# First cross-attention: value products of undivided weights, with VectorE multiplying by turned reciprocals, and the mask conversion on GpSimd

## The chip, the core and the metric

The kernel runs on one core of a Trainium2 chip as one launch. The metric is device time in microseconds (us), the median of the runs. Five engines work from queues of their own and meet only at semaphores: TensorE (PE in the profile; PEld is its weight load), VectorE (DVE), ScalarE (ACT), GpSimd (POOL) and SyncE (SP), which here only issues DMAs. An instruction starts when the one before it on its engine lets it and its semaphores have counted far enough. Matmul results land in PSUM (8 banks of 512 floats in each of 128 partitions), everything else lives in SBUF.

## The reference

The program is a two-layer decoder on 64 batch elements of 128 x 128. Six blocks follow one another, each adding to x: self-attention, cross-attention and feed-forward of layer 0, then the same three of layer 1. The change is in the second block alone:

```python
def _L0_xattn_ref(query, key_in, value, group_prob, mask, ...):     # query = layernorm(x), key_in = value = ctx
    H = 16                                                          # heads of 8
    q, k, v = split(query @ wq_k + wq_b), split(key_in @ wk_k + wk_b), split(value @ wv_k + wv_b)
    logits = einsum('bhqd,bhkd->bhqk', q, k) / sqrt(dh)
    logits = logits + (1.0 - mask)[:, None] * -1000000000.0
    attn = softmax(logits, axis=-1)                                 # 128 queries x 77 keys per head
    attn = attn * group_prob[:, None, :, :]
    out = einsum('bhqk,bhkd->bhqd', attn, v)
    return merge_heads(out) @ wo_k + wo_b
```

The division of the softmax can be made on the weights (128 x 77 per head) or, since it is one number per query and head, on the value products (128 x 8 per head).

## The kernel before

`l0_cross` works on quads of four batch elements; 16 quads go through. `n` (0 to 3) is the element in its quad; one score tile holds one element: 128 queries x 16 heads x 77 keys = 128x1232. For each element TensorE writes masks and scores into four PSUM banks (`scores`, L1209 and L1213), VectorE takes the maximum per head and subtracts it into `score` (`maximum` L1480, `subtract` L1486), ScalarE takes the exponential in place (`exp` L1347), VectorE sums (`denominators` L1492) and inverts (`reciprocals` L1498), GpSimd multiplies by the gate (`gates` L1412) and then by the reciprocal (`weights` L1419), TensorE turns the result in two halves (`turn_weights` L1225), ScalarE copies it out (`turned` L1354) and TensorE forms the value products in PSUM bank PV (`values` L1238). When a quad's four elements are done, ScalarE copies PV to `yT` (`outputs_copy` L1359), TensorE projects (`project` L1246, L1249) and VectorE adds to x (`residual` L1503).

The scores have one set of four banks, so `scores(n + 1)` waits for `subtract(n)`. One more bank, MISC, serves in turn the turned input (`turn_input` L1168, copied by `input_copy` L1327), the values (`values_in` L1195, copied by `values_copy` L1471), the projection, the queries (`queries` L1177, copied by L1333), the turned context and the keys.

The order on each engine is written out by hand in a function `segment(c, h, p, l)`, run once per quad: `c` is the current quad, `p` the one before it, `h` the next, `l` the one after that. There are four such functions, for TensorE, ScalarE, GpSimd and VectorE; the quads 1 to 13 have all four roles present, and the last two segments drain. In VectorE's segment the scores of elements 1, 2 and 3 of `c` and of element 0 of `h` are treated, and the mask conversion of `l` (`masks` L1465, int32 to fp16) stands between `maximum(c, 3)` and `residual(p)`. In TensorE's, the end of `p` comes first (three halves of `values`), then `values_in(h)`.

Of the kernel before, what the change touches and what calls it, by code (L numbers as in the profile page):

```python
# [1100 lines left out]
def l0_cross(core, psum, inp):  # L1101
# [10 lines left out]
    with ExitStack() as ctx:  # L1112
        outer, core.ctx = core.ctx, ctx
        sem = sems(core, "x0", "xn xnT_ps xnT q_ps qT ctxT_ps ctxT kT_ps kexp v_ps v neg s_ps max sub exp sum rden gated "
                               "weighted pT_ps pT pv_ps yT o_ps x_out stats mean ve rstd shift",
                   "ctx_in0 ctx_in1 gate_in0 gate_in1 mask_in0 mask_in1 blank")
# [13 lines left out]
        gated = sb("gated", [P, 2, H * NCTX])  # L1130
        mx, den, rden = sb("mx", [P, 2, H]), sb("den", [P, 2, H]), sb("rden", [P, 2, H])
        pT = sb("pT", [P, 2, J, 4 * P])
# [30 lines left out]
        def _(pe):  # L1163
# [27 lines left out]

            def values_in(q):
                pe.wait_ge(sem["xnT"], q.at + UNIT)
                for b in range(QUAD):
                    ins = pe.matmul(psum[0:NCTX, MISC, b * C:(b + 1) * C], ctxT[:, b * NCTX:(b + 1) * NCTX],  # L1195
                                    core.w["l0x_v"][:], start=True, stop=True)
                ins.then_inc(sem["v_ps"], UNIT)
# [19 lines left out]
            def turn_weights(q, n, half, before):  # L1217
                if half == 0:
                    pe.wait_ge(sem["weighted"], q.at + UB * (n + 1))
                if n or half or before:  # L1220
                    pe.wait_ge(sem["pT"], q.at + UB * n + 2 * half)
                for j in (2 * half, 2 * half + 1):
                    for g in range(4):
                        at = (4 * g + j) * NCTX
                        ins = pe.transpose(psum[0:NCTX, TURN + j % 2, g * P:(g + 1) * P], gated[:, n % 2, at:at + NCTX],  # L1225
                                           core.ident)
                    ins.then_inc(sem["pT_ps"], 1)
# [25 lines left out]
            def segment(c, h, p, l):  # L1253
                if p:
                    values(p, 2, 1)
                    values(p, 3, 0)
                    values(p, 3, 1)
                if h:
                    values_in(h)
                if c:  # L1260
                    turn_weights(c, 0, 0, p)
                    scores(c, 3, p)
                if p:
                    project(p, h)
                if c:
                    turn_weights(c, 0, 1, p)
                    values(c, 0, 0)
# [38 lines left out]
        def _(act):  # L1306
# [48 lines left out]

            def outputs_copy(q):
                act.wait_ge(sem["pv_ps"], q.at + UNIT)
                act.wait_ge(sem["o_ps"], q.at)
                act.copy(yT[:], psum[:, PV, :]).then_inc(sem["yT"], UNIT)  # L1359

            def segment(c, h, p, l):
# [12 lines left out]
                if l:  # L1374
                    normalise(l, (0, 1))
                if c:
                    exp(c, 1)
                if p:
                    outputs_copy(p)
                if c:  # L1380
                    turned(c, 0, (0, 1), p)
                    exp(c, 2)
                    turned(c, 0, (2, 3), p)
# [21 lines left out]
        def _(pool):  # L1405
# [8 lines left out]

            def weights(q, n):
                pool.wait_ge(sem["gated"], q.at + UB * (n + 1))
                pool.wait_ge(sem["rden"], q.at + UB * (n + 1))
                g = heads(gated[:, n % 2, :])
                pool.tensor_tensor(g, g, bc(rden[:, n % 2, :], 2, NCTX), ALU.mult).then_inc(sem["weighted"], UB)  # L1419

# [11 lines left out]
            def segment(c, h, p, l):  # L1432
                if p:
                    weights(p, 0)
                    for n in range(1, QUAD):
                        gates(p, n, True)
                        weights(p, n)
                if l:
                    roots(l, c)
                if c:  # L1440
                    gates(c, 0, p)

            roots(Quad(1, 0), None)
# [4 lines left out]
        def _(dve):  # L1448
            def statistics(q, c):
# [9 lines left out]
                ins.then_inc(sem["mean"], UNIT)  # L1459

            def masks(q, c):
                dve.wait_ge(sem[f"mask_in{q.s}"], arrived(q, 4))
                if c:
                    dve.wait_ge(sem["s_ps"], c.at + UNIT)
                dve.tensor_scalar(neg[q.s][:], mask[q.s][:], -1.0, FAR_UNIT, ALU.add, ALU.mult).then_inc(sem["neg"], UNIT)  # L1465

# [27 lines left out]
            def reciprocals(q, n, before):  # L1494
                dve.wait_ge(sem["sum"], q.at + UB * (n + 1))
                if n >= 2 or before:
                    dve.wait_ge(sem["weighted"], q.at + UB * (n - 1))
                dve.reciprocal(rden[:, n % 2, :], den[:, n % 2, :]).then_inc(sem["rden"], UB)  # L1498

# [5 lines left out]
            def segment(c, h, p, l):  # L1505
                if l:
                    statistics(l, c)
                if c:
                    maximum(c, 1)
                    subtract(c, 1, p)  # L1510
                    denominators(c, 0)
                    reciprocals(c, 0, p)
                    maximum(c, 2)
                    subtract(c, 2, p)
# [3 lines left out]
                if c:  # L1518
                    reciprocals(c, 1, p)
                    maximum(c, 3)  # L1520
                if l:
                    masks(l, c)
                if p:
# [14 lines left out]
            dve.memset(v[0][:], 0.0).then_inc(sem["blank"], 1)  # L1538
            masks(first, None)
            dve.wait_ge(sem["blank"], 2)  # L1540
# [1729 lines left out]
```

## Time and profile before

| | us |
|---|---|
| three timed runs | 2290.86, 2292.15, 2293.18 |
| their median | 2292.15 |
| span of the profiled execution (first to last instruction) | 2295.1 |
| first cross-attention within it | about 421 to 842 |

The profiled execution has no time of its own on record beside this span; the span is 2.95 us above the median of the timed runs. Busy shares of the span: PE 79%, DVE 75%, ACT 65%, POOL 53%. These are averages over six blocks with different limits; what counts for the change is the stretch from 421 to 842 us, and in it the order of events within one segment. The timeline gives, for each instruction, its start, its duration, and in brackets how long its engine stood idle before it and what ended that.

### The profile page before, as it was taken

The page shows a single profiled execution, that of the slowest core. Times are in us where ns is not written, and L with a number is a line of the kernel's source. Part 1 is how long each engine was busy: PE and PEld are TensorE (multiplying, and loading weights), DVE is VectorE, ACT ScalarE, POOL GpSimd, SP SyncE. Part 2 cuts the span into 40 slices and gives each one's busy share as a digit, 9 for nine tenths or more (in the row PEclk, how much of TensorE's full clock was granted, in tenths as well). Part 3 has the DMA queues.
Part 4 walks back from the last instruction along what each step waited for, and adds up shares of the span by engine and source line. Part 5 has one row for each costly group of instructions (what it writes and reads, how often), then busy time and mean ns, then how long its engine had stood idle before and what let it go on. Part 6 is the DMA issues. An engine that isn't in the chain of part 4 may idle for free. (4 is left out here: it accounts for less than half of the span.)

```text
span 2295.1 us, 51130 instructions
## 1 busy us (share of the span) xinstructions
PE 1817.0 (79%) x16165; PEld 1329.8 (58%) x16174; DVE 1722.4 (75%) x4051; ACT 1494.8 (65%) x2635; POOL 1210.7 (53%) x1170
## 2 busy tenths in 40 slices
PE   2777777699999953444478579999968999999998
PEld 2565665366666641222246457777745777777776
DVE  4899997488888859999867458888846665666653
ACT  1788888477777745555468567787725666666665
POOL 2566666388888856878768358888840000000000
PEclk8799999699999975555589789999989999999999
DMA  5000000111101020000000000000000000000000
GB/s 144 1 1 0 0 0 2 31 24 33 22 22 33 15 85 27 0 0 0 1 1 0 12 7 9 5 8 5 1 1 1 10 9 7 3 9 9 9 9 10
DMA packets 63116, 32.46 MB, mean 14 GB/s; under 512 B 27737, under 2 KB 59569, under 8 KB 63025
## 3 DMA queue, kind: packets, MB, share of 16 engines
q1 hardware_dynamic: 60576, 30.42, 4.9%
q10 hardware_dynamic: 2448, 0.90, 0.2%
q8 instruction: 47, 0.77, 0.1%
q14 instruction: 45, 0.36, 0.1%
HBM read 27.12 MB, written 4.19 MB: 14 GB/s over the span
## 5 line engine op out<-in xcount | busy, mean ns | idle before, releaser
L3188 DVE SCALAR_TENSOR_TENSOR m_z<-psum,bias_col,m_hb 128x304 f32<-128x304 f32 x256 | 135.0, 532 | 145.1 <-ACT m_hb L3033 137.9
L182 POOL TENSOR_SCALAR mln_ve<-mln_mv 128x4 f32<-128x4 f32 x16 | 3.8, 236 | 432.2 <-DVE mln_mv L160 432.2
L3033 ACT ACTIVATE m_hb<-psum,bias_col 128x304 f32<-128x304 f32 x256 | 131.3, 513 | 140.3 <-PE psum L2929 137.4
L2932 PE MATMUL psum<-m_xt,w_gate 128*128 128x304 f32 x512 | 174.3, 422 | 7.6 <-DVE m_z L3188 7.2
L1412 POOL TENSOR_TENSOR x_gated<-x_score,x_gate 128x1232 f32<-128x1232 f32 x64 | 168.5, 2633 | 13.5 <-ACT x_score L1347 10.5
L2929 PE MATMUL psum<-m_xt,w_fc 128*128 128x304 f32 x512 | 174.2, 422 | 0.6 <-ACT m_xt L3025 0.6
L2941 PE MATMUL psum<-m_hid,w_proj 128*128 128x304 f32 x512 | 170.2, 419 | 0.0
L1354 ACT COPY x_pT<-psum 77x512 f32<-77x512 f32 x256 | 136.2, 582 | 46.1 <-PE psum L1225 44.5
L470 POOL TENSOR_SCALAR_AFFINE_SELECT a_prob<-a_prob 128x1024 f32<-128x1024 f32 x128 | 137.5, 1096 | 53.9 <-ACT a_prob L515 53.1
L1419 POOL TENSOR_TENSOR x_gated<-x_gated,x_rden 128x1232 f32<-128x1232 f32 x64 | 143.8, 2247 | 36.1 <-DVE x_rden L1498 31.1
L509 ACT ACTIVATE a_prob<-psum 128x1024 f32<-128x1024 f32 x128 | 129.6, 1030 | 45.4 <-PE psum L619 25.1
L1225 PE MATMUL psum<-const,x_gated 128*77 128x128 f32 x1024 | 140.4, 281 | 4.1 <-ACT x_pT L1354 2.1
L1225 PEld LDWEIGHTS psum<-const,x_gated 128*77 128x77 f32 x1024 | 117.5, 151 | 39.4 <-issue 21.0
L515 ACT ACTIVATE a_prob<-a_prob 128x1024 f32<-128x1024 f32 x128 | 134.6, 1069 | 0.1
L2932 PEld LDWEIGHTS psum<-m_xt,w_gate 128*128 128x128 f32 x512 | 96.0, 190 | 46.6 <-DVE m_z L3188 14.8
L3040 ACT ACTIVATE m_hid<-m_z 128x304 f32<-128x304 f32 x256 | 114.8, 449 | 9.3 <-DVE m_z L3188 8.6
L2941 PEld LDWEIGHTS psum<-m_hid,w_proj 128*128 128x128 f32 x512 | 96.7, 190 | 32.6
L1620 PE MATMUL psum<-wq,f_xqT 128*128 128x512 bf16 x64 | 37.8, 590 | 93.8 <-DVE f_h L1848 67.5
L1480 DVE TENSOR_REDUCE x_mx<-psum 128x16 f32<-128x1232 f32 x64 | 91.8, 1434 | 23.4 <-PE psum L1213 22.7
L2929 PEld LDWEIGHTS psum<-m_xt,w_fc 128*128 128x128 f32 x512 | 90.1, 190 | 22.7 <-ACT m_xt L3025 1.0
L1492 DVE TENSOR_REDUCE x_den<-x_score 128x16 f32<-128x1232 f32 x64 | 91.3, 1427 | 15.8 <-ACT x_score L1347 15.8
L1486 DVE TENSOR_TENSOR x_score<-psum,x_mx 128x1232 f32<-128x1232 f32 x64 | 92.1, 1438 | 5.0 <-DVE x_mx L1480 1.1
(407 smaller groups left out, 5569.8 us busy)
## 6 DMA issues: line engine op xcount, KB each, us to landing
x_ctx<-in_ctx_dram SPq DMA_DIRECT2D x32, 154.0 KB
x_mask<-in_mask_BxSxS_ik_dram SPq DMA_DIRECT2D x64, 77.0 KB, 2.6
x_resident<-in_x_dram SPq DMA_DIRECT2D x8, 512.0 KB, 7.0
out_dram<-x_resident SPq DMA_DIRECT2D x8, 512.0 KB, 3.2
x_gate<-in_fside_BxSxS_dram SPq DMA_DIRECT2D x16, 154.0 KB, 2.5
w_fc<-in_L_ffn_w_c_fc_dram SPq DMA_DIRECT2D x1, 2048.0 KB, 9.2
w_gate<-in_L_ffn_w_gate_dram SPq DMA_DIRECT2D x1, 2048.0 KB, 14.2
const<-in_const_dram SPq DMA_DIRECT2D x1, 607.0 KB, 6.5
```

The costliest lines, as they stand in the source:

```text
L470: pool.affine_select(out=v, in_=v, compare_op=ALU.is_ge, fill=0.0, base=0, pattern=[[0, 8], [1, P]], channel_multiplier=-1).then_inc(sem[" ...
L509: act.activation(prob[:, m % RING, :], psum[:, b0:b0 + 2, :].rearrange("p g t -> p (g t)"), ACT.Tanh, scale=S_SCALE).then_inc(sem["tanh"], UH)
L515: act.activation(v, v, ACT.Exp, scale=CAP).then_inc(sem["p"], UH)
L1225: ins = pe.transpose(psum[0:NCTX, TURN + j % 2, g * P:(g + 1) * P], gated[:, n % 2, at:at + NCTX], core.ident)
L1354: act.copy(pT[0:NCTX, n % 2, j, :], psum[0:NCTX, TURN + j % 2, :]).then_inc(sem["pT"], 1)
L1412: pool.tensor_tensor(heads(gated[:, n % 2, :]), heads(score[:, n, :]), bc(gate[q.s][:, n, :], 1, H), ALU.mult).then_inc(sem["gated"], UB)
L1419: pool.tensor_tensor(g, g, bc(rden[:, n % 2, :], 2, NCTX), ALU.mult).then_inc(sem["weighted"], UB)
L2929: pe.matmul(psum[:, 2 + k % 2, 0:N * K], core.w_fc[:, e, f * P:(f + 1) * P], rhs, start=True, stop=True).then_inc(sem["h_ps"], PER_STEP)
L2932: pe.matmul(psum[:, 4 + k % 2, 0:N * K], core.w_gate[:, e, f * P:(f + 1) * P], rhs, start=True, stop=True).then_inc(sem["g_ps"], PER_STEP)
L2941: ins = pe.matmul(psum[:, 6 + e % 2, 0:N * K], core.w_proj[:, e, f, :], hid[:, k % 4, :], start=(f == 0), stop=(f == NF - 1))
L3033: act.activation(hb[:, k % 2, :], psum[:, 2 + k % 2, 0:N * K], ACT.Identity, bias=bias[:, fcb + k:fcb + k + 1]).then_inc(sem["h"], PER_STEP)
L3188: dve.scalar_tensor_tensor(out=z[:, k % 2, :], in0=psum[:, 4 + k % 2, 0:N * K], scalar=bias[:, gb + k:gb + k + 1], in1=hb[:, k % 2, :], op ...
```

## The change

Four things are done. (1) GpSimd no longer multiplies the 128x1232 weights by the reciprocals; the turned weights and the value products are made of undivided weights. (2) The quad's 128 x 64 reciprocals are widened on GpSimd to 128 x 512 (`spread`: each repeated 8 times), turned by four transposes on TensorE into bank MISC (`turn_reciprocals`), and copied by ScalarE (`reciprocals_copy`, in place of `outputs_copy`, but ahead of `exp(c, 1)`). VectorE multiplies the PV bank by that copy into `yT` (`scale_outputs`), between `reciprocals(c, 0)` and `maximum(c, 2)`. (3) The mask conversion moves from VectorE to GpSimd. (4) On TensorE `values_in(h)` moves behind `scores(c, 3)`, and `project(p)` behind `turn_weights(c, 0, 1)`.

```diff
         sem = sems(core, "x0", "xn xnT_ps xnT q_ps qT ctxT_ps ctxT kT_ps kexp v_ps v neg s_ps max sub exp sum rden gated "
-                               "weighted pT_ps pT pv_ps yT o_ps x_out stats mean ve rstd shift",
+                               "pT_ps pT pv_ps spread r_ps recip yT o_ps x_out stats mean ve rstd shift",
...
-        mx, den, rden = sb("mx", [P, 2, H]), sb("den", [P, 2, H]), sb("rden", [P, 2, H])
+        mx, den, rden = sb("mx", [P, 2, H]), sb("den", [P, 2, H]), pair("rden", [P, QUAD, H])
+        wide, recip = sb("wide", [P, QUAD, C]), sb("recip", [P, QUAD * P])
...
-            def values_in(q):
+            def turn_reciprocals(q, h, c):
+
+                pe.wait_ge(sem["spread"], q.at + UNIT)
+                if h:
+                    pe.wait_ge(sem["xnT"], h.at + UNIT)
+                elif not c:
+                    pe.wait_ge(sem["x_out"], q.at)
+                for b in range(QUAD):
+                    ins = pe.transpose(psum[:, MISC, b * P:(b + 1) * P], wide[:, b, :], core.ident)
+                ins.then_inc(sem["r_ps"], UNIT)
+
+            def values_in(q, p):
                 pe.wait_ge(sem["xnT"], q.at + UNIT)
+                if p:
+                    pe.wait_ge(sem["recip"], p.at + UNIT)
...
-                    pe.wait_ge(sem["weighted"], q.at + UB * (n + 1))
+                    pe.wait_ge(sem["gated"], q.at + UB * (n + 1))
...
                     values(p, 3, 1)
-                if h:
-                    values_in(h)
+                    turn_reciprocals(p, h, c)
                 if c:
                     turn_weights(c, 0, 0, p)
                     scores(c, 3, p)
+                if h:
+                    values_in(h, p)
+                if c:
+                    turn_weights(c, 0, 1, p)
                 if p:
                     project(p, h)
                 if c:
-                    turn_weights(c, 0, 1, p)
                     values(c, 0, 0)
...
-            def outputs_copy(q):
-                act.wait_ge(sem["pv_ps"], q.at + UNIT)
-                act.wait_ge(sem["o_ps"], q.at)
-                act.copy(yT[:], psum[:, PV, :]).then_inc(sem["yT"], UNIT)
+            def reciprocals_copy(q):
+                act.wait_ge(sem["r_ps"], q.at + UNIT)
+                act.wait_ge(sem["yT"], q.at)
+                act.copy(recip[:], psum[:, MISC, :]).then_inc(sem["recip"], UNIT)
...
                     normalise(l, (0, 1))
+                if p:
+                    reciprocals_copy(p)
                 if c:
                     exp(c, 1)
-                if p:
-                    outputs_copy(p)
...
-            def weights(q, n):
-                pool.wait_ge(sem["gated"], q.at + UB * (n + 1))
-                pool.wait_ge(sem["rden"], q.at + UB * (n + 1))
-                g = heads(gated[:, n % 2, :])
-                pool.tensor_tensor(g, g, bc(rden[:, n % 2, :], 2, NCTX), ALU.mult).then_inc(sem["weighted"], UB)
+            def masks(q, p):
+                pool.wait_ge(sem[f"mask_in{q.s}"], arrived(q, 4))
+                if p:
+                    pool.wait_ge(sem["s_ps"], p.at + UNIT)
+                pool.tensor_scalar(neg[q.s][:], mask[q.s][:], -1.0, FAR_UNIT, ALU.add, ALU.mult).then_inc(sem["neg"], UNIT)
+
+            def spread(q):
+                pool.wait_ge(sem["rden"], q.at + UNIT)
+                pool.wait_ge(sem["r_ps"], q.at)
+                pool.tensor_copy(wide[:].rearrange("p b (h d) -> p (b h) d", d=DH),
+                                 bc(rden[q.s][:].rearrange("p b h -> p (b h)"), 2, DH)).then_inc(sem["spread"], UNIT)
...
                 if p:
-                    weights(p, 0)
-                    for n in range(1, QUAD):
-                        gates(p, n, True)
-                        weights(p, n)
+                    gates(p, 1, True)
+                    gates(p, 2, True)
+                if h:
+                    masks(h, p)
+                if p:
+                    gates(p, 3, True)
                 if l:
                     roots(l, c)
                 if c:
                     gates(c, 0, p)
+                if p:
+                    spread(p)
...
             def reciprocals(q, n, before):
                 dve.wait_ge(sem["sum"], q.at + UB * (n + 1))
-                if n >= 2 or before:
-                    dve.wait_ge(sem["weighted"], q.at + UB * (n - 1))
-                dve.reciprocal(rden[:, n % 2, :], den[:, n % 2, :]).then_inc(sem["rden"], UB)
+                if before:
+                    dve.wait_ge(sem["spread"], before.at)
+                dve.reciprocal(rden[q.s][:, n, :], den[:, n % 2, :]).then_inc(sem["rden"], UB)
+
+            def scale_outputs(q):
+                dve.wait_ge(sem["pv_ps"], q.at + UNIT)
+                dve.wait_ge(sem["recip"], q.at + UNIT)
+                dve.wait_ge(sem["o_ps"], q.at)
+                dve.tensor_tensor(yT[:], psum[:, PV, :], recip[:], ALU.mult).then_inc(sem["yT"], UNIT)
...
                     reciprocals(c, 0, p)
+                if p:
+                    scale_outputs(p)
+                if c:
                     maximum(c, 2)
...
-                if l:
-                    masks(l, c)
                 if p:
                     residual(p)
```

VectorE, second segment of the loop, before, from `reciprocals(c, 0)` to `residual(p)` (`x_mx` the maxima, `x_den` the sums, `x_rden` their reciprocals, `x_v` the values, `x_neg` the converted mask):

```order
L1498 RECIPROCAL x_rden<-x_den 128x16
L1479 REGISTER_ALU
L1480 TENSOR_REDUCE x_mx<-psum 128x16
L1486 TENSOR_TENSOR x_score<-psum,x_mx 128x1232
L1492 TENSOR_REDUCE x_den<-x_score 128x16
L1471 TENSOR_TENSOR x_v<-psum,b_l0x_bv 77x64x8
L1498 RECIPROCAL x_rden<-x_den 128x16
L1480 TENSOR_REDUCE x_mx<-psum 128x16
L1462 ISA
L1465 TENSOR_SCALAR x_neg<-x_mask 128x616
L1503 ISA
L1503 TENSOR_TENSOR x_resident<-x_resident,psum 128x512
```

Here the conversion (L1465) stands ahead of `residual(p)`, and nothing stands between `reciprocals(c, 0)` and `maximum(c, 2)`. The same place on VectorE after the change (`x_yT` the scaled value products, `x_recip` the turned reciprocals):

```order
L1517 RECIPROCAL x_rden<-x_den 128x16
L1523 TENSOR_TENSOR x_yT<-psum,x_recip 128x512
L1498 REGISTER_ALU
L1499 TENSOR_REDUCE x_mx<-psum 128x16
L1505 TENSOR_TENSOR x_score<-psum,x_mx 128x1232
L1511 TENSOR_REDUCE x_den<-x_score 128x16
L1490 TENSOR_TENSOR x_v<-psum,b_l0x_bv 77x64x8
L1517 RECIPROCAL x_rden<-x_den 128x16
L1499 TENSOR_REDUCE x_mx<-psum 128x16
L1528 ISA
L1528 TENSOR_TENSOR x_resident<-x_resident,psum 128x512
```

`scale_outputs` (L1523) now stands ahead of `maximum(c, 2)`, and the mask conversion is gone.

TensorE, from `turn_input(h)` to `queries(h)` in the same segment, before (`x_xn` the normalised input, `x_gated` the weights to be turned, `x_pT` the turned ones):

```order
L1168 MATMUL psum<-const,x_xn 128x128 x4
L1238 MATMUL psum<-x_pT,x_v 32x128 x24
L1195 MATMUL psum<-w_l0x_v,x_ctxT 77x128 x4
L1225 MATMUL psum<-const,x_gated 77x128 x8
L1205 REGISTER_ALU
L1209 MATMUL psum<-x_neg,far 64x308 x8
L1213 MATMUL psum<-x_kexp,x_qT 128x308 x4
L1246 MATMUL psum<-bo_rows,ones 128x512
L1249 MATMUL psum<-w_l0x_o,x_yT 128x128 x4
L1221 REGISTER_ALU
L1225 MATMUL psum<-const,x_gated 77x128 x8
L1238 MATMUL psum<-x_pT,x_v 32x128 x8
```

Here the values stand behind the value products of `p`, and the projection right behind `scores(c, 3)`. TensorE at the same place after (`x_wide` the widened reciprocals):

```order
L1169 MATMUL psum<-const,x_xn 128x128 x4
L1252 MATMUL psum<-x_pT,x_v 32x128 x24
L1201 MATMUL psum<-const,x_wide 128x128 x4
L1239 MATMUL psum<-const,x_gated 77x128 x8
L1219 REGISTER_ALU
L1223 MATMUL psum<-x_neg,far 64x308 x8
L1227 MATMUL psum<-x_kexp,x_qT 128x308 x4
L1209 MATMUL psum<-w_l0x_v,x_ctxT 77x128 x4
L1235 REGISTER_ALU
L1239 MATMUL psum<-const,x_gated 77x128 x8
L1260 MATMUL psum<-bo_rows,ones 128x512
L1263 MATMUL psum<-w_l0x_o,x_yT 128x128 x4
```

The transposes of the widened reciprocals (L1201) stand where the values stood; the values (L1209) now follow the scores, and the projection follows the second half of the turned weights.

## Rows read from the trace of the kernel before

**Rows 1.** Windows: stretch, length, busy (xcount) PE PEld DVE ACT POOL, clock, DMA, GB/s.

```profile
650.00:675.00 25.00, 22.80 (x291) 16.91 (x292) 21.75 (x29) 18.66 (x34) 21.28 (x13) 1.00 0.11 25
```

**Rows 2.** Timeline of VectorE, one segment: start, duration, instruction, idle before it.

```profile
643.03 1.44 DVE L1486 TENSOR_TENSOR x_score<-psum,x_mx 128x1232 f32<-128x1232 f32 x1
...
645.90 0.25 DVE L1498 RECIPROCAL x_rden<-x_den 128x16 f32<-128x16 f32 x1
646.13 1.44 DVE L1480 TENSOR_REDUCE x_mx<-psum 128x16 f32<-128x1232 f32 x1
647.66 1.44 DVE L1486 TENSOR_TENSOR x_score<-psum,x_mx 128x1232 f32<-128x1232 f32 x1
650.17 1.44 DVE L1492 TENSOR_REDUCE x_den<-x_score 128x16 f32<-128x1232 f32 x1 [1.06 <-ACT x_score L1347]
...
653.91 1.59 DVE L1465 TENSOR_SCALAR x_neg<-x_mask 128x616 f16<-128x616 int32 x1
655.43 0.67 DVE L1503 TENSOR_TENSOR x_resident<-x_resident,psum 128x512 f32 x1
656.03 1.43 DVE L1486 TENSOR_TENSOR x_score<-psum,x_mx 128x1232 f32<-128x1232 f32 x1
...
659.78 1.44 DVE L1480 TENSOR_REDUCE x_mx<-psum 128x16 f32<-128x1232 f32 x1 [0.64 <-PE psum L1213]
...
667.61 1.44 DVE L1486 TENSOR_TENSOR x_score<-psum,x_mx 128x1232 f32<-128x1232 f32 x1 [0.19 <-DVE x_mx L1480]
```

**Rows 3.** Timeline of TensorE in the same segment.

```profile
644.53 0.74 PE L1209 MATMUL psum<-x_neg,far 128*64 128x308 f16 x8 [0.47 <-DVE x_score L1486]
...
645.93 1.10 PE L1225 MATMUL psum<-const,x_gated 128*77 128x128 f32 x8
646.86 0.60 PE L1168 MATMUL psum<-const,x_xn 128*128 128x128 f32 x4
647.39 1.52 PE L1238 MATMUL psum<-x_pT,x_v 77*32 77x128 f32 x48
648.84 1.10 PE L1195 MATMUL psum<-w_l0x_v,x_ctxT 128*77 128x128 f32 x8
```

**Rows 4.** Timeline of ScalarE in the same segment.

```profile
647.59 0.59 ACT L1327 COPY x_xnT<-psum 128x512 f32<-128x512 f32 x1
...
648.84 1.22 ACT L1347 ACTIVATE x_score<-x_score 128x1232 f32<-128x1232 f32 x1
649.97 0.57 ACT L1359 COPY x_yT<-psum 128x512 f32<-128x512 f32 x1
```

**Rows 5.** Groups by line, GpSimd, whole span: busy, mean ns, idle before.

```profile
L1419 POOL TENSOR_TENSOR x_gated<-x_gated,x_rden 128x1232 f32<-128x1232 f32 x64 | 143.8, 2247 | 36.1 <-DVE x_rden L1498 31.1 <-ACT x_score L1347 0.8
...
L478 POOL CAST a_kparts<-a_sq 128x1024 f16<-128x1024 f32 x16 | 16.6, 1036 | 0.0
```

**Rows 6.** Timeline of TensorE: what followed gaps, at three places.

```profile
164.55 0.65 PE L581 MATMUL psum<-const,a_xn 128*128 128x128 f32 x4 [2.92 <-DVE a_kqT L356]
...
388.09 0.58 PE L606 MATMUL psum<-ident_half,a_kparts 128*128 128x128 f16 x4 [3.07 <-POOL a_kparts L483]
...
462.74 1.15 PE L1209 MATMUL psum<-x_neg,far 128*64 128x308 f16 x8 [2.24 <-DVE x_score L1486]
...
465.16 1.64 PE L1225 MATMUL psum<-const,x_gated 128*77 128x128 f32 x8
```

**Rows 7.** One window behind the first of these gaps; columns as in rows 1.

```profile
166.00:168.00 2.00, 1.95 (x40) 1.98 (x44) 1.14 (x5) 2.00 (x3) 0.00 (x0) 0.50 0.00 0
```

**Rows 8.** Timeline: first and last full segment on VectorE, and the stage's end.

```profile
472.90 1.44 DVE L1486 TENSOR_TENSOR x_score<-psum,x_mx 128x1232 f32<-128x1232 f32 x1 [0.19 <-DVE x_mx L1480]
...
787.42 1.44 DVE L1486 TENSOR_TENSOR x_score<-psum,x_mx 128x1232 f32<-128x1232 f32 x1
...
831.11 1.99 PE L1225 MATMUL psum<-const,x_gated 128*77 128x128 f32 x8
...
841.65 0.69 DVE L1503 TENSOR_TENSOR x_resident<-x_resident,psum 128x512 f32<-128x512 f32 x1 [15.93 <-PE psum L1249]
```

More of the change, by code:

```diff
@@ L1375, in segment @@
                     normalise(l, (0, 1))
+                if p:
+                    reciprocals_copy(p)
                 if c:
                     exp(c, 1)
-                if p:
-                    outputs_copy(p)
-                if c:
                     turned(c, 0, (0, 1), p)
@@ L1459, in statistics @@
                 ins.then_inc(sem["mean"], UNIT)
[L1461 to L1465, printed above, removed]
             def values_copy(q, p):
@@ L1538, in _ @@
             dve.memset(v[0][:], 0.0).then_inc(sem["blank"], 1)
-            masks(first, None)
             dve.wait_ge(sem["blank"], 2)
```

## The prediction

> **What bounds the kernel now.** I read the windows of the stage first [rows 1]: inside the first cross-attention, in 25 us, TensorE is busy 22.8, VectorE 21.75, GpSimd 21.28 and ScalarE 18.66, at full clock (1.00). No engine is full, three are near it; such a stage is set by who waits for whom. So I then read one segment in the timelines of VectorE, TensorE and ScalarE [rows 2 to 4]. The reader is to see one chain that goes round once per quad: the subtraction of element 1 ends on VectorE at 643.03 + 1.44 = 644.47; TensorE starts the next scores at 644.53; the same subtraction of the next quad ends at 667.61 + 1.44 = 669.05 [rows 2, 3]. Over the thirteen full segments from 472.90 to 787.42 the period is 314.52 / 13 = 24.19 us [rows 8]. Whatever lengthens the way from one such end to the next lengthens the kernel thirteen times over; whatever is taken from an engine off this way is worth nothing.
>
> GpSimd is off it. Its division of the weights takes 2.25 us four times a segment, 143.8 us in the stage [rows 5], but it stands idle ahead of these (36.1 us, 31.1 of it for VectorE's reciprocals), so it follows and does not lead.
>
> **The change part by part.** I count from 0 at the end of the subtraction of element 1 (644.47 before).
>
> *The new link, first half of the round.* Before, VectorE goes straight on: reciprocal at 645.90, maximum of element 2 at 646.13, its subtraction ends at 647.66 + 1.44 = 649.10 [rows 2], that is at 4.63. Now the scaling stands ahead of that maximum and waits for the copy of the turned reciprocals. When does that copy come? TensorE: scores from 0.06; turned weights of the last element of the previous quad at 1.46; turning of the next input at 2.39; three halves of value products at 2.92; the place where the values stood, and where the four new transposes stand, is reached at 648.84 - 644.47 = 4.37 [rows 3]. None of this can be earlier, since it starts with the scores that wait for this subtraction. Four transposes of 128x128 took 0.60 there (the turning of the input) [rows 3]: 4.97. ScalarE started to copy the turned input 0.13 after its end (647.59 against 646.86 + 0.60) [rows 3, 4]: 5.10. A copy of 128x512 out of PSUM took 0.57 [rows 4]: 5.67. From ScalarE to VectorE it was 0.11 (648.84 + 1.22 = 650.06 to 650.17) [rows 2, 4]: the scaling starts at 5.78, though VectorE is free at 1.66 (646.13). It reads PSUM and SBUF, 128x512, like the residual, behind which the next instruction stood 0.60 later (655.43, 656.03) [rows 2]: the maximum of element 2 starts at 6.38, and its subtraction ends as much later as before (649.10 - 646.13 = 2.97) at 9.35. **Term 1: 9.35 - 4.63 = +4.72 us per segment.** Behind the waiting scaling stand that maximum and subtraction, and on TensorE the scores of element 3, which wait for the banks.
>
> *Second half of the round.* Count anew from the end of that subtraction (0'). Before, the residual started at 655.43 - 649.10 = 6.33' behind a wait for the exponential (1.06), the sum, the values and the mask conversion (1.59) [rows 2]. Now the conversion is gone and the sum need not wait, but the values come behind the scores of element 3: scores 0.06' to 1.46' (1.40, 644.53 to 645.93), values 1.10 to 2.56' [rows 3], VectorE 0.13 later at 2.69', while its sum was done at 1.35'. The values' copy about 0.6 as the residual's, reciprocal 0.25, maximum 1.36 to the next instruction: about 4.87'. The projection needs the values copied (3.4'), is eight products like the values' and a bias product (1.3 estimated from 1.10), and so also ends near 4.87'. Residual at 4.87'. From there on the order is as before (residual, queries, turned weights, scores, maximum at 659.78 and so on to 669.05). **Term 2: 4.87 - 6.33 = -1.46.** Without the conversion's removal it would be about +0.1.
>
> *GpSimd.* It loses 4 x 2.25 = 9.0 us a segment [rows 5] and gains the conversion and the widening. Neither has a row there. The nearest is a one-input cast of 128x1024 in 1.04 us [rows 5]; 128x616 and 128x512 lie between 0.5 and 1.6 each (the upper end VectorE's own conversion [rows 2]); I take 0.7. Both are hidden: with 21.28 busy in 25 less 9.0 plus 1.4 it has some 11 us free. The widening must be done at 4.37; it stands behind the gate product of the next quad's element 0, whose end I put at about 1.8, so it ends near 2.7, 1.7 us early. At 1.6 it would still be hidden; above 2.6 each further microsecond would go into term 1.
>
> *ScalarE* exchanges one copy of 0.57 for another of the same size; the exponential of element 1 comes later (from 4.37 to about 5.6) but its sum now comes at 9.3, so this costs nothing. *TensorE* gets 0.53 us of transposes; with 22.8 in 25 before and a longer period this is covered too, and is inside term 1 where it is on the chain.
>
> *The clock.* The new wait opens a gap on TensorE: after the transposes it has one half of turned weights (to about 5.9), then waits for the subtraction at 9.35: 3.5 us idle, once a segment. In this trace such a gap is answered by the clock. Five gaps of 2.83 to 3.07 us stand in the self-attention (the first shown at 164.55 and the last at 388.09) [rows 6]; behind each the granted clock went from 1.00 to 0.50, that is 2.4 to 1.2 GHz [rows 7]. In the fill of this very stage a gap of 2.24 did it: scores and turned weights then took 462.74 to 465.16 + 1.64 = 466.80, 4.06 us, against 644.53 to 645.93 + 1.10 = 647.03, 2.50 us [rows 3, 6]. The scores and values behind the new gap are on the chain. **Term 3: +1.5 us per segment** (4.06 - 2.50 = 1.56); bounds 0 (no fall) and 3 (two such stretches behind each gap).
>
> A page of the Trainium skill speaks against this third term: "TensorE: Matmul & The Clock Gate", Part 1 (the HAM clock gate), says that for modelling "the ramp penalty is <1% of a typical kernel span". By that one would leave the term out and get the time of rival A. The rows show the fall behind every such gap, and here the gap would return in each segment, so I count it each time.
>
> *Ends.* In the fill the conversion stood ahead of the subtraction for which TensorE waited 2.24 [rows 6]; without it about -2. The last two segments and the tail took 841.65 + 0.69 - 788.86 = 53.5 us before [rows 8]. By the same walk: one segment without statistics 9.35 + 16.9 + 1.5 = 27.7; then 8.8 to the subtraction of element 2, about 7.4 to that of element 3, 1.35 and 2.6 for exponential and gate (no division behind it), 11.2 for the tail as before from 831.11, and about 1.9 there for the new transposes and the second step behind them: 33.3. Together 61.0, +7.5.
>
> **The sum.** 13 x (4.72 - 1.46 + 1.5) = 13 x 4.76 = 61.9; +7.5; -2: +67 us. The profiled span (2295.1) is 2.95 above the median of the timed runs, and the sum is a difference, so I put it on the median: 2292.15 + 67 = 2359.
>
> **Rivals.**
> *A. No fall of the clock.* Terms 1 and 2 alone: 13 x 3.26 = 42.4, ends about +3, total 2338. For it: the clock was 1.00 in the steady part [rows 1], whose gaps are shorter. Against: rows 6 and 7.
> *B. Two low stretches behind each gap.* 13 x 6.26 = 81, ends +9: 2382. For it: behind the gap at 388.09 the matmuls ran at the low clock for longer than behind the others. Against: those others, four of the five.
> *C. Part of term 1 is absorbed,* because some step of the second half shortens (the projection or the queries find their operands waiting): 2297 to 2326. Against: the walk of the second half has VectorE busy about 16 of 18 us; at most 2 us a segment are there to be had.
> *D. Faster.* GpSimd, not the chain, sets the period: its division sits between exponential and turned weights. If the turned weights, and with them everything on TensorE ahead of the new transposes, come so early that the copy is ready when VectorE gets to the scaling, the period falls to TensorE's work: 22.8 x 24.19 / 25 + 0.53 + 0.6 of waits = 23.2, or -1.0 x 13, and the tail loses two divisions (-4.5) and the fill 2: 2273. It decides where the copy comes before 1.66 instead of 5.67; against it stands that the transposes follow scores which themselves start at 0.06.
>
> **How the numbers follow.** Forecast 58%, A 17%, B 10%, C 7%, D 5%, no change 3%. The likeliest gives 2359. The range leaves out D, no change, most of C and what lies beyond B: 2326 to 2382. The runs scatter by about 0.1%, so 0.2% (4.6 us) is about what can be told from no change; slower 0.92, same 0.03, faster 0.05.
>
> **What would show it.** In the profile after: VectorE idle some 4 us ahead of the scaling in each segment, released by ScalarE's copy; TensorE idle 3 to 4 us ahead of the scores of element 3, released by the subtraction; a period of about 29 us on the subtractions (27.5 under A, 30.5 under B, 23 under D); granted clock below 1.00 in most windows of the stage; GpSimd's busy time down by about 120 us. The prediction is wrong if the scaling does not wait, if the widening is late (then the idle time ahead of the transposes is GpSimd's), or if the period is the old one.

## The result, and the profile after

| | before | after |
|---|---|---|
| median of the runs, us | 2292.66 | 2372.53 |
| ratio, 95% interval | 1 | 1.0339 [1.0322, 1.0355] |
| span of the profiled execution, us | 2295.1 | 2370.8 |
| GpSimd busy in the span, us | 1210.7 | 1085.4 |

The kernel became slower by 80 us on the medians, 75.7 on the spans. (After stands for three runs, 2369.59 to 2374.6; a fourth, at 9311 us with a mean clock of 0.167, is left out; the median with it is 2373.57. Before stands for four runs here, 2290.86 to 2299.29.)

To compare runs I cut each segment at three events on VectorE, as the prediction did: **A** from the end of the subtraction of element 1 to that of element 2; **B** from there to the start of the residual; **C** from there to the next end of the subtraction of element 1. Means over the thirteen full segments, us. "Tail" is what follows the last of these ends in the stage, "first" the first of them.

| | A | B | C | period | first | tail |
|---|---|---|---|---|---|---|
| before | 4.65 | 6.34 | 13.20 | 24.19 | 474.34 | 53.48 |
| after | 9.51 | 7.02 | 13.21 | 29.73 | 470.29 | 61.02 |

13 x 5.54 = 72.0 for the segments, 7.5 for the tail, -4.1 for the fill: 75.5 of the 75.7 us. The whole loss is in this stage, C has not changed, and the loss sits in A and B.

Windows of after, the stretch of [rows 1], columns as there:

```profile
650.00:675.00 25.00, 20.56 (x239) 15.27 (x239) 16.77 (x18) 14.82 (x28) 11.05 (x6) 0.93 0.00 0
```

Every engine is less busy than before, which is what a longer wait looks like. Of fifteen such windows from 480 to 855 us one has a clock of 1.00, the others 0.86 to 0.97.

Timeline of VectorE after, one segment (start, duration, instruction, idle before), against [rows 2]:

```profile
648.80 1.44 DVE L1505 TENSOR_TENSOR x_score<-psum,x_mx 128x1232 f32<-128x1232 f32 x1 [0.19 <-DVE x_mx L1499]
...
651.67 0.25 DVE L1517 RECIPROCAL x_rden<-x_den 128x16 f32<-128x16 f32 x1
656.13 0.69 DVE L1523 TENSOR_TENSOR x_yT<-psum,x_recip 128x512 f32<-128x512 f32 x1 [4.21 <-ACT x_recip L1375]
656.74 1.43 DVE L1499 TENSOR_REDUCE x_mx<-psum 128x16 f32<-128x1232 f32 x1
658.36 1.44 DVE L1505 TENSOR_TENSOR x_score<-psum,x_mx 128x1232 f32<-128x1232 f32 x1 [0.19 <-DVE x_mx L1499]
...
663.58 0.69 DVE L1490 TENSOR_TENSOR x_v<-psum,b_l0x_bv 77x512 f32<-77x512 f32 x1 [2.44 <-issue]
...
666.13 0.69 DVE L1528 TENSOR_TENSOR x_resident<-x_resident,psum 128x512 f32 x1 [0.40 <-PE psum L1263]
```

Timeline of TensorE after: the same segment, ahead of it another one, against [rows 3]:

```profile
508.91 1.24 PE L1223 MATMUL psum<-x_neg,far 128*64 128x308 f16 x8 [3.62 <-DVE x_score L1505]
510.07 1.41 PE L1227 MATMUL psum<-x_kexp,x_qT 32*128 32x308 f32 x8
511.42 1.99 PE L1209 MATMUL psum<-w_l0x_v,x_ctxT 128*77 128x128 f32 x8
...
654.61 0.66 PE L1201 MATMUL psum<-const,x_wide 128*128 128x128 f32 x4
...
659.86 0.74 PE L1223 MATMUL psum<-x_neg,far 128*64 128x308 f16 x8 [3.72 <-DVE x_score L1505]
660.53 1.04 PE L1227 MATMUL psum<-x_kexp,x_qT 32*128 32x308 f32 x8
661.50 1.99 PE L1209 MATMUL psum<-w_l0x_v,x_ctxT 128*77 128x128 f32 x8
663.28 1.57 PE L1239 MATMUL psum<-const,x_gated 128*77 128x128 f32 x8
```

Timeline of ScalarE after, the copy that the scaling waits for, against [rows 4]:

```profile
655.35 0.59 ACT L1375 COPY x_recip<-psum 128x512 f32<-128x512 f32 x1 [0.56 <-issue]
```

Groups by line of GpSimd and VectorE after, from 430 to 905 us (busy, mean ns, idle before), against [rows 5]:

```profile
L1434 POOL TENSOR_SCALAR x_neg<-x_mask 128x616 f16<-128x616 int32 x15 | 10.6, 705 | 0.1
L1523 DVE TENSOR_TENSOR x_yT<-psum,x_recip 128x512 f32<-128x512 f32 x15 | 10.4, 692 | 63.2 <-ACT x_recip L1375 63.2
L1439 POOL COPY x_wide<-x_rden 128x512 f32<-128x512 f32 x15 | 9.1, 608 | 0.0
```

The reader is to see one wait (4.21 us of VectorE ahead of the scaling, 63.2 us in all), the second wait that it makes on TensorE (3.72 ahead of the scores of element 3), and slow matmuls behind that: the values took 1.99 us where the same eight took 1.10 before [rows 3].

### The profile page after: what moved, and what is told of

Its sections match the earlier page's. It is cut to its first block and busy times, and to the rows that moved or that the text cites. A ratio compares the mean times of both kernels' runs of the same rounds, so it can differ in the third digit from the quotient of the medians.

```text
span 2370.8 us, 51223 instructions
## 1 busy us (share of the span) xinstructions
PE 1848.0 (78%) x16229; PEld 1355.0 (57%) x16238; DVE 1705.7 (72%) x4051; ACT 1496.7 (63%) x2635; POOL 1085.4 (46%) x1138
## 5 line engine op out<-in xcount | busy, mean ns | idle before, releaser
L1239 PEld LDWEIGHTS psum<-const,x_gated 128*77 128x77 f32 x1024 | 124.0, 156 | 35.0 <-issue 20.7
L1223 PE MATMUL psum<-x_neg,far 128*64 128x308 f16 x512 | 54.6, 340 | 70.9 <-DVE x_score L1505 69.9
L1363 ACT ACTIVATE x_score<-x_score 128x1232 f32<-128x1232 f32 x64 | 79.0, 1234 | 28.6 <-DVE x_score L1505 28.6
```

## The experiments

All ratios are against the kernel before in the same session. First, parts of the changed kernel undone or covered.

| run | median | ratio, 95% | A | B | C | period | tail |
|---|---|---|---|---|---|---|---|
| e1_scale_late | 2284.64 | 0.9957 [0.9942, 0.9972] | 4.68 | 6.00 | 13.21 | 23.89 | 50.2 |
| e2_fill_gap | 2444.41 | 1.0658 [1.0635, 1.0682] | 9.51 | 11.77 | 13.21 | 34.49 | 70.8 |
| e7_fill_16 | 2338.46 | 1.0196 [1.018, 1.0211] | 9.51 | 4.91 | 13.21 | 27.62 | 57.0 |
| e3_masks_back | 2388.45 | 1.0412 [1.039, 1.0434] | 9.51 | 8.23 | 13.32 | 31.06 | 59.6 |
| e4_values_early | 2356.63 | 1.0254 [1.0221, 1.0288] | 9.51 | 5.98 | 13.21 | 28.70 | 59.1 |

**The place of the scaling (e1).** Only its place on VectorE is moved, behind the subtraction of element 2:

```diff
-                if p:
-                    scale_outputs(p)
                 if c:
                     maximum(c, 2)
                     subtract(c, 2, p)
+                if p:
+                    scale_outputs(p)
+                if c:
                     denominators(c, 1)
```

> The changed kernel with one move on VectorE: the scaling of the value products stands behind the subtraction of element 2 instead of ahead of its maximum. Theory (the scaling's wait for the turned reciprocals stretches the round, and the clock follows the gap it opens): no long gap on TensorE, clock 1.00 in the steady part, period of the element-1 subtractions 24.0 to 24.6 us instead of 29.7, so 2290 to 2302 us. Rival (the new order on TensorE, values and projection later, is what costs): the period stays above 27.5, at least 2340 us.

A falls back to 4.68, the clock is 1.00 in the windows from 480 to 830 us, and the kernel is faster than the one before. The time lies below the range expected, and the period, 23.89, just below the 24.0 to 24.6. Timeline of VectorE in e1:

```profile
640.40 1.44 DVE L1505 TENSOR_TENSOR x_score<-psum,x_mx 128x1232 f32<-128x1232 f32 x1
643.11 0.69 DVE L1523 TENSOR_TENSOR x_yT<-psum,x_recip 128x512 f32<-128x512 f32 x1 [1.26 <-ACT x_recip L1375]
```

The scaling still waits 1.26 us, but with the scores' banks already free. The loss comes from the order on one engine, not from the arithmetic that was added.

**The clock behind the gap (e2, e7).** TensorE's new gap is filled with matmuls that nobody reads, 48 or 16 a segment, into rows of a bank that is free there:

```diff
+            def filler(n):
+                for _ in range(n):
+                    pe.matmul(psum[96:128, TURN, 0:P], core.ident[:, 0:32], core.ident, start=True, stop=True)
...
                     turn_weights(c, 0, 0, p)
+                    if p:
+                        filler(48)
                     scores(c, 3, p)
```

> The changed kernel with 48 more matmuls (128 columns, about 0.065 us each, 3.1 us in all) on TensorE in the gap ahead of the scores of element 3; nobody reads what they write. Theory: VectorE still waits 4.2 us for the copy of the reciprocals, but the clock stays at 1.00; the way from the subtraction of element 2 to the residual falls from a mean of 7.0 to about 4.9 us, the period from 29.7 to 27.6, so about 2342 us (2335 to 2350). Rival (the clock costs little because other waits cover it): within 8 us of 2371.

With 48 the filler outlasted the gap (a matmul took 0.222 us, 10.67 / 48, and not 0.065), so its time says nothing about the clock; it delays the scores instead (B 11.77). From the trace of e2 one thing can still be read: from the start of these scores to the residual it is 4.86 us (659.17 to 664.03), where after has 6.27 (659.86 to 666.13). e7 repeats the test with `filler(16)`.

> As the run with 48 more matmuls in the gap, but with 16: there one took 0.197 us (9.4 us for all) and so outlasted the gap; 16 take about 3.1 us and end ahead of it. Theory: clock 1.00, VectorE still waits 4.2 us for the copy of the reciprocals, from the subtraction of element 2 to the residual 4.9 us (it was that from the start of the scores in the long run too), period 27.6 us, 2338 to 2350 us. Rival (the clock costs little): within 8 us of the changed kernel's 2372.

Timeline of TensorE and of VectorE in e2, and then of TensorE in e7:

```profile
648.58 10.67 PE L1206 MATMUL psum<-const 128*32 128x128 f32 x96
659.17 0.73 PE L1227 MATMUL psum<-x_neg,far 128*64 128x308 f16 x8
```

```profile
664.03 0.69 DVE L1534 TENSOR_TENSOR x_resident<-x_resident,psum 128x512 f32 x1
```

```profile
645.89 3.68 PE L1206 MATMUL psum<-const 128*32 128x128 f32 x32
649.68 0.74 PE L1227 MATMUL psum<-x_neg,far 128*64 128x308 f16 x8
650.34 0.80 PE L1231 MATMUL psum<-x_kexp,x_qT 32*128 32x308 f32 x8
651.08 1.10 PE L1213 MATMUL psum<-w_l0x_v,x_ctxT 128*77 128x128 f32 x8
```

Windows of e7, columns as in [rows 1]:

```profile
650.00:675.00 25.00, 24.05 (x304) 18.07 (x299) 18.24 (x27) 17.75 (x32) 11.09 (x10) 1.00 0.11 25
```

In e7 the waits and A are as in after (9.51), the clock is 1.00, the values take 1.10 again, and B is 4.86 to 4.91 in all thirteen segments. So in after the clock costs 7.02 - 4.91 = 2.11 us a segment, and 61.02 - 56.98 = 4.0 in the tail, together 31.5; on the medians it is 2372.53 - 2338.46 = 34 us, as expected. TensorE in e7 does more work than in after and the kernel is faster.

**The conversion back on VectorE (e3)**, ahead of the residual, where it stood before; the rest as in after:

```diff
             def segment(c, h, p, l):                  # VectorE
...
                     maximum(c, 3)
+                if l:
+                    masks(l, c)
                 if p:
                     residual(p)
...
             def segment(c, h, p, l):                  # GpSimd
...
-                if h:
-                    masks(h, p)
```

> The changed kernel with the mask conversion back on VectorE, at its old place ahead of the residual. Theory: the conversion takes 0.5 us where GpSimd rests and 1.6 us beside its products, and the residual waits 0.4 to 0.9 us there for the projection in any case, so 0.3 to 1.1 us more per segment: 2375 to 2387 us. Rival (taking it off VectorE brought nothing): within 3 us of 2371. Other rival (it brought the full 1.5 us): 2391 us.

B grows by 1.21 us, and the time lies 1.5 us above the range expected. In the changed kernel, moving the conversion was worth some 16 us.

**The values into the gap (e4).** On TensorE `values_in(h)` is put ahead of `scores(c, 3)`, in the gap:

```diff
                     turn_weights(c, 0, 0, p)
-                    scores(c, 3, p)
                 if h:
                     values_in(h, p)
                 if c:
+                    scores(c, 3, p)
                     turn_weights(c, 0, 1, p)
```

> The changed kernel with the values' products on TensorE ahead of the scores of element 3, inside the gap, instead of behind them. Theory: VectorE no longer waits for the values (2.4 to 3.3 us in the trace), the gap shrinks from 3.6 to about 2.5 us, the scaling still waits 4.2 us; period down by 1.0 to 2.3 us, so 2340 to 2358 us. Rival (the residual then waits as long for the projection): within 5 us of 2371.

B falls by 1.04, as expected of values that are off the way, and the time is in the range. Timeline of TensorE in e4, a segment:

```profile
651.05 1.07 PE L1209 MATMUL psum<-w_l0x_v,x_ctxT 128*77 128x128 f32 x8
654.83 1.24 PE L1223 MATMUL psum<-x_neg,far 128*64 128x308 f16 x8 [2.71 <-DVE x_score L1505]
...
659.55 1.91 PE L1263 MATMUL psum<-w_l0x_o,x_yT 128*128 128x128 f32 x8
```

The gap, now 2.71 us, is still followed by the low clock (the projection takes 1.91 against 1.05 in e7's trace), and the residual waits for the projection (2.64 us in this segment) in place of the values.

Next, parts of the change made in the kernel before, to test the prediction's sentence that what is taken from GpSimd is worth nothing.

| run | median | ratio, 95% | A | B | C | period | tail |
|---|---|---|---|---|---|---|---|
| e5_no_division | 2273.0 | 0.9916 [0.9901, 0.9931] | 4.68 | 4.94 | 13.39 | 23.01 | 46.4 |
| e6_masks_pool | 2278.64 | 0.9934 [0.9919, 0.995] | 4.70 | 5.15 | 13.50 | 23.36 | 49.1 |
| e8_reordered | 2281.9 | 0.9949 [0.9935, 0.9962] | 4.68 | 5.53 | 13.50 | 23.71 | 50.3 |
| e9_masks_between | 2274.1 | 0.991 [0.9893, 0.9926] | 4.70 | 4.68 | 13.58 | 22.96 | 49.1 |
| e10_no_div_masks | 2272.14 | 0.9902 [0.9886, 0.9919] | 4.74 | 4.60 | 13.63 | 22.97 | 46.4 |

**No division at all (e5)** (the division of the softmax is left out and nothing is put in its place):

```diff
-                    weights(p, 0)
                     for n in range(1, QUAD):
                         gates(p, n, True)
-                        weights(p, n)
...
```

> The kernel before, without GpSimd's division of the weights (left out of the computation; VectorE still makes the reciprocals). Theory: GpSimd is off the round, so the period stays within 0.3 us of 24.2; only the tail loses about two divisions (4.5 us) and the fill one or two: 2282 to 2291 us. Rival (GpSimd's 21.3 us of 25 set the period): the period falls to about 23, 2270 to 2276 us.

It is 19 us faster: the time is in the rival's range, against my theory. But the trace shows another way to it than a GpSimd that sets the period. Timelines of VectorE and of GpSimd in e5:

```profile
642.49 0.47 DVE L1457 TENSOR_SCALAR x_neg<-x_mask 128x616 f16<-128x616 int32 x1
642.88 0.68 DVE L1493 TENSOR_TENSOR x_resident<-x_resident,psum 128x512 f32 x1
```

```profile
638.99 2.60 POOL L1412 TENSOR_TENSOR x_gated<-x_score,x_gate 128x1232 f32<-128x1232 f32 x1 [3.88 <-ACT x_score L1347]
643.42 2.58 POOL L1412 TENSOR_TENSOR x_gated<-x_score,x_gate 128x1232 f32<-128x1232 f32 x1 [1.84 <-PE psum L1225]
```

VectorE's conversion, 1.59 in [rows 2], takes 0.47 us here, with GpSimd idle (638.99 + 2.60 = 641.59 to 643.42). Its mean over the segments from 480 to 780 us falls from 1.72 to 0.47, which is 1.25 of B's 1.40. The other part is the tail, -7.1. Timeline of GpSimd before, at the moment of the conversion of [rows 2]:

```profile
652.92 2.25 POOL L1419 TENSOR_TENSOR x_gated<-x_gated,x_rden 128x1232 f32<-128x1232 f32 x1
655.13 2.81 POOL L1412 TENSOR_TENSOR x_gated<-x_score,x_gate 128x1232 f32<-128x1232 f32 x1
```

The conversion begins while a division (L1419) runs and ends at 653.91 + 1.59 = 655.50, 0.33 behind the division's end (655.17). So it is in all thirteen full segments (0.32 to 0.34): before, VectorE's conversion, and with it the residual, waited for the division.

**Only the conversion moved (e6)**, to GpSimd behind its last division:

```diff
                         weights(p, n)
+                if h:
+                    masks(h, p)
                 if l:
                     roots(l, c)
...
```

> The kernel before with the mask conversion moved to GpSimd (behind the last division of a quad) and nothing else. Theory: the residual comes up to 1.5 us earlier, the wait of 1.2 us ahead of the queries goes, period down by 0.3 to 1.0 us, and the fill gains 2 to 4: 2275 to 2288 us. Rival (GpSimd, with 0.7 us more on 21.3 of 24.2, becomes the bound): 2290 to 2300 us.

That alone gains some 14 us, in the range expected, with all of the division still there. In every other segment TensorE waited 0.61 us for GpSimd's weights.

**The changed kernel reordered (e8)**: the scaling behind `denominators(c, 1)`, `exp(c, 1)` ahead of the reciprocals' copy, the values in the gap, the projection right behind the scores.

```diff
-                if p:
-                    scale_outputs(p)
                 if c:
                     maximum(c, 2)
                     subtract(c, 2, p)
                     denominators(c, 1)
+                if p:
+                    scale_outputs(p)
...
```

> The changed kernel in another order: on VectorE the scaling behind the sum of element 1, on ScalarE the exponential of element 1 ahead of the copy of the reciprocals, on TensorE the values ahead of the scores of element 3 and the projection right behind them. Theory (with the scaling's wait hidden, the round is VectorE's own work and TensorE's): no gap over 1.5 us on TensorE, clock 1.00, period 23.4 to 24.0 us, tail as in the run with the late scaling: 2270 to 2283 us. Rival (the late scaling alone had all there is to gain): 2282 to 2288 us.

It beats the kernel before, but does no better than e6: in the orders tried, the new arithmetic brings nothing that moving the conversion alone doesn't. At 2281.9 the time lies where the two ranges meet and does not decide between them; the period, 23.71, is the theory's.

**Two runs to settle it (e9, e10).** e9 is e6 with the conversion between two steps where GpSimd stood idle; e10 is e6 without the division, so that neither disturbs VectorE (the division is left out there as in e5).

```diff
                         gates(p, n, True)
+                        if n == 2 and h:
+                            masks(h, p)
                         weights(p, n)
...
```

> The kernel before with the mask conversion alone moved to GpSimd, as in the run that gave 2278.64 us, but placed between the gate product and the division of element 2, where GpSimd there stood idle for VectorE's reciprocal, instead of behind the last division. Theory (in the even segments of that run TensorE waited 0.61 us for a GpSimd that the conversion had made late; in the gap the conversion of about 0.7 us costs nothing): even and odd segments become alike, the period falls from 23.36 to 22.9-23.2 us, and the time is 2266-2276 us. Rival (GpSimd has no slack left in a segment, and the wait only moves to another gate product or division): the period stays at 23.3-23.6 and the time at 2277-2283 us.

> The kernel before with GpSimd's division left out (the output lacks the division of the softmax) and the mask conversion moved from VectorE to GpSimd. Theory (leaving out the division gained by 13 x 1.2 us only because VectorE's conversion ran undisturbed, 0.47 instead of 1.59 us, and in the tail): with the conversion off VectorE nothing more than those 0.5 us is to be had per segment, the residual starts 4.4-4.9 us behind the subtraction of element 2, the period is 22.5-23.1 us (23.01 with the division alone left out) and the time 2264-2274 us. Rival (GpSimd's work in itself sets a part of the period): without division and with GpSimd free the period falls below 22.4 us and the time below 2262 us.

Windows, columns as in [rows 1], of e9 and then of e10:

```profile
600.00:650.00 50.00, 48.29 (x634) 35.56 (x632) 43.84 (x57) 39.35 (x71) 46.90 (x28) 1.00 0.12 25
```

```profile
600.00:650.00 50.00, 48.13 (x630) 35.65 (x629) 43.86 (x57) 39.28 (x71) 28.05 (x20) 1.00 0.12 25
```

GpSimd's busy time differs by 18.85 us in 50, the period by 0.01: 22.96 and 22.97; both times are in the ranges of the theories. With the conversion off VectorE the division is worth nothing in a segment; only the tail differs, 49.1 against 46.4. TensorE is busy 48.29 and 48.13 of 50. Among the kernels with the division in them e9 has the lowest median of this study: 2274.1 us, below both the one before and the one after.

## Why the prediction was right, and where it was off

Forecast 2359 (2326 to 2382), measured 2372.53: the sign, the mechanism of the loss and the range held; two terms were mis-sized, one agreed by luck, and what was said of GpSimd held in part only.

- **Term 1, the new wait: held.** Counted from 650.24 (648.80 + 1.44): the transposes began at 4.37 (654.61), as forecast to the hundredth; the copy came at 5.11 (5.10), the scaling at 5.89 (5.78), the subtraction of element 2 ended at 9.56 (9.35). Mean +4.86 against +4.72, and e1 shows that it is the place of the scaling.
- **Term 2, the shorter second half: held.** At full clock (e7) B is 4.91, forecast 4.87; -1.43 against -1.46. e3 shows that without the conversion's removal 1.21 of it is gone (B 8.23 against 7.02).
- **Term 3, the clock: right in kind, too small.** Forecast +1.5 a segment, measured +2.11 (e7 against after). The estimate came from a single low stretch in the fill, scores and turned weights [rows 6]. Behind the new gap the stretch runs on through the values (1.99 for 1.10) into the turned weights (1.57). There are two sorts of segment: in six of the thirteen the residual starts 6.32 to 6.46 behind the subtraction, +1.5 on the mean over e7; in the other seven, such as that at 508.91 where already the first scores run slowly, 7.14 to 7.74, +2.6. My sum took one sort for all. 13 x 0.61 = 8 us of the miss.
- The Trainium skill's sentence, in "TensorE: Matmul & The Clock Gate", Part 1, that "the ramp penalty is <1% of a typical kernel span", is about the warm-up and doesn't carry over to a gap that recurs: here the clock cost 34 us, 1.4% of the time.
- **Ends.** The tail was +7.54, forecast +7.5, and that is luck. The segment behind the thirteen took 29.67 where 27.7 was forecast (27.26 in e7, at full clock), and what follows the last subtraction 14.89 where 17.05 was. The 11.2 in that sum came from a stretch of before at the low clock [rows 8]; after, it runs at full clock. Timeline of TensorE after, near the end of the stage:

```profile
909.22 1.10 PE L1239 MATMUL psum<-const,x_gated 128*77 128x128 f32 x8
911.04 1.10 PE L1239 MATMUL psum<-const,x_gated 128*77 128x128 f32 x8 [0.72 <-ACT x_pT L1370]
```

  From the first of these rows to the end of the stage (917.86) it is 8.64 us, with the new transposes in it, where 11.2 + 1.9 was forecast. The fill was -4.1 against -2 (-4.5 counted from the first subtraction of the stage): I had counted the wait of 2.24 [rows 6] and not the low clock behind it, though I had priced that clock (1.56) two paragraphs earlier. Without the conversion that wait is 0.57 and the scores and weights behind it run at full clock; in e6, with only the conversion moved, the fill counted in the same way is -3.4.
- **GpSimd.** Conversion and widening, 0.7 each forecast, took 0.705 and 0.608 us; the widening ended at 652.64, 1.97 ahead of its need (forecast 1.7); GpSimd's busy time fell by 125 us (120). All hidden, as forecast.
- **"Whatever is taken from an engine off this way is worth nothing": this failed.** For GpSimd's own time it is right (e9 against e10). But GpSimd's division lengthened one of VectorE's instructions that was on the way, the conversion of [rows 2]; I took its 1.59 us for the price of the conversion, and 1.12 of it (1.59 - 0.47) was GpSimd's. So "GpSimd is off it" does not hold for the kernel before either. Rival D expected a gain through GpSimd's division; that e5, without the division, comes to 2273.0 and D to 2273 is luck, since the period of e5 does not fall because GpSimd is free (e10).
- Of the miss, 13.5 us, term 3 is 8; term 1's 0.14 x 13 = 1.8 and the fill's -2.1 cancel; most of the rest is that the sum was made on spans: the one before lay 2.95 us above the median that I added it to, the one after lies 1.7 below its own. In executions of before that have both on record the span is 2.0 below the time, so the one profiled took some 2297 us (an estimate), within the scatter of 2287 to 2299.

The reason for the loss, then: the change took 9 us a segment from an engine whose own time the chain did not need. All that this work cost the chain, some 1.2 us a segment through the conversion, goes as well when the conversion alone is moved (e9 against e10). The price was a wait put in the middle of the one chain that goes round, and the low clock behind it.

## What to carry to other kernels

Before moving arithmetic off an engine, look for the chain that goes round once per iteration, and put the consumer of a new long path (here transposes, copy, scaling) where nothing on that chain stands behind it: the same change cost 3.4% or gained 0.4% by the place of one instruction. A gap that returns in each iteration on TensorE is to be priced with the slow matmuls that follow it, and from several such stretches, not one. And a duration read on one engine may hold the time of another: compare several instances of it with what the neighbour does at that moment before calling the neighbour free.

## What was not expected of the hardware

**VectorE's conversion waits for GpSimd.** The same instruction (128x616, int32 to fp16) took 0.47 us in the full segments of e5 and 1.58 to 1.88 in those before (0.47 to 2.78 in the fill). Timelines of VectorE and of GpSimd before, in the fill:

```profile
458.46 2.78 DVE L1465 TENSOR_SCALAR x_neg<-x_mask 128x616 f16<-128x616 int32 x1
```

```profile
458.33 2.58 POOL L1412 TENSOR_TENSOR x_gated<-x_score,x_gate 128x1232 f32<-128x1232 f32 x1
```

The same in e3:

```profile
640.82 1.78 DVE L1482 TENSOR_SCALAR x_neg<-x_mask 128x616 f16<-128x616 int32 x1
```

```profile
639.69 2.58 POOL L1427 TENSOR_TENSOR x_gated<-x_score,x_gate 128x1232 f32<-128x1232 f32 x1 [5.08 <-PE psum L1239]
```

The GpSimd instruction that was already running ends at 458.33 + 2.58 = 460.91 and at 642.27; the conversion ends at 461.24 and 642.60, both times 0.33 later. Before and in e3 there are 30 conversions that met a running GpSimd instruction, and all end 0.32 to 0.35 behind it; the one of each kernel that met none took 0.47. The conversion doesn't run slowly beside GpSimd: it stands until GpSimd's instruction is over and then takes 0.33 us. It goes the other way too: before, the gate product that GpSimd starts as the division ends overlaps these 0.33 us and takes 2.81 or 2.82 in each full segment, the others 2.58 or 2.59. The Trainium skill has this rule, in "SBUF — State Buffer", Who interferes with whom, for VectorE instructions in a mode with two ports, which a `tensor_scalar` can enter: whichever of the two engines issues first holds the port pair that they share for its whole instruction, and the other blocks; the rows agree with the blocking, and no run here shows the mode itself. VectorE's subtraction, which reads PSUM, takes 1.44 us on the mean with the division and without (before, e5).

**Small matmuls into the same rows of a bank.** The filler's pieces (two to a matmul), 32 columns wide and all to the same 32 rows of the bank, followed one another at 10.67 / 96 = 0.111 us; the value products, as wide but to four groups of rows in turn, at 1.52 / 48 = 0.032 [rows 3]. That is why 48 of them outlasted the gap. The weight loads of both take 0.110 us each; the filler's follow one another (8.97 us of them between 650 and 659 us of e2), while the 48 of the value products are through in 1.25 us. They also differ in the partitions that they read (128 against 77); which of the two makes the difference was not tried.
